# Probabilities times values in 64-column halves for every tile, and a new static order of all items

**Profile.** One profiled execution on the slowest core, in us unless ns is written; L12 is line 12 of the kernel. 1 busy time (PEld: TensorE's weight loads), 2 busy tenths in 40 slices (PEclk: granted clock), 3 DMA queues, 4 the chain that ended last, 5 costly groups with the idle time before them and its releaser, 6 DMA issues.

```text
span 124.4 us, 3067 instructions; the slowest of 8 cores (123.1 to 124.4 us)
## 1 busy us (share of the span) xinstructions
PE 112.0 (90%) x1054; PEld 90.2 (73%) x1054; DVE 85.4 (69%) x243; ACT 89.7 (72%) x220; POOL 75.7 (61%) x75
## 2 busy tenths in 40 slices
PE   6975898998999989999999999989989899889880
PEld 4643567786798778689867788878768787778760
DVE  1467999999674695669947964597796037463882
ACT  4177357999789598754999699859937958966340
POOL 0200999999994999656988783489799400130200
PEclk9999999999999999999999999999999999999999
DMA  3899984030000000300000003000000030000011
GB/s 59 184 262 317 310 251 152 14 84 1 8 0 0 5 0 0 86 0 5 0 3 8 0 0 75 13 5 0 0 5 0 0 86 0 5 3 0 0 42 42
DMA packets 3742, 6.30 MB, mean 51 GB/s; under 512 B 542, under 2 KB 1694, under 8 KB 3728
## 3 DMA queue, kind: packets, MB, share of 16 engines
q1 hardware_dynamic: 3728, 6.12, 18.2%
HBM read 4.79 MB, written 0.26 MB: 41 GB/s over the span
## 4 chain that ended last, share of the span: by engine, by line
PE 60%; DVE 17%; issue 7%; DMA 6%; ACT 4%; SPq 1%; POOL 1%; DVEq 1%; POOLq 0%; ACTq 0%
PE psum L1055 6%; PE psum L1107 6%; DMA rotate_sb<-in_rotate 6%; PE psum L1036 6%; PE psum L1015 4%; PE psum L1116 4%; PE psum L928 4%; PE psum L1046 4%; PE psum L1001 3%; PE psum L931 3%; PE psum L929 3%; PE psum L989 3%; DVE kb L764 2%; PE psum L1006 2%; ACT oT L587 2%
## 5 line engine op out<-in xcount | busy, mean ns | idle before, releaser
L429 POOL TENSOR_TENSOR rstd<-var_eps,minus_half 128x1 f32<-128x1 f32 x12 | 6.6, 552 | 25.1 <-DVE var_eps L686 25.0
L571 ACT ACTIVATE prob<-psum,nmax 128x128 f32<-128x128 f32 x64 | 17.8, 377 | 0.5 <-DVE nmax L771 0.3
L449 POOL TENSOR_TENSOR q_rnorm<-q_ssq_c,minus_half 128x8 f32<-128x8 f32 x8 | 13.2, 1646 | 4.1 <-DVE q_ssq_c L745 4.1
L468 POOL TENSOR_TENSOR ka<-ka,kb 128x512 f32<-128x512 f32 x8 | 10.2, 1277 | 7.3 <-DVE kb L764 7.3
L1107 PE MATMUL psum<-hnT,w_sb 128*114 128x128 f32 (+1 forms) x96 | 13.8, 276 | 0.0
L443 POOL TENSOR_TENSOR k_rnorm<-k_ssq_c,minus_half 128x8 f32<-128x8 f32 x8 | 13.2, 1644 | 0.6 <-DVE k_ssq_c L732 0.6
L928 PE MATMUL psum<-wqkv_hi,hT_hi 128*128 128x512 f32 x24 | 11.5, 480 | 1.0 <-DVE hT_lo L715 0.5
L587 ACT ACTIVATE oT<-psum 128x512 f32<-128x512 f32 x8 | 4.8, 598 | 10.5 <-PE psum L1046 10.4
L1107 PEld LDWEIGHTS psum<-hnT,w_sb 128*114 128x114 f32 (+1 forms) x96 | 11.8, 178 | 0.6 <-issue 0.3
L607 ACT ACTIVATE gl<-psum,b_sb 114x128 f32<-114x128 f32 (+1 forms) x24 | 8.5, 367 | 5.0 <-PE psum L1107 4.8
L455 POOL TENSOR_TENSOR qa<-qa,qb 128x512 f32<-128x512 f32 x8 | 10.2, 1272 | 3.0 <-DVE qb L755 3.0
(11 more groups left out here) (125 smaller groups left out, 313.1 us busy)
## 6 DMA issues: line engine op xcount, KB each, us to landing
wqkv_sb<-in_wqkv SPq DMA_DIRECT2D x6, 256.0 KB, 10.2
v_mid<-v_sb SPq DMA_DIRECT2D x8, 130.0 KB, 2.3
w_sb<-in_w SPq DMA_DIRECT2D x1, 682.0 KB
wo_sb<-in_wo SPq DMA_DIRECT2D x1, 512.0 KB, 9.9
late_sb<-in_late SPq DMA_DIRECT2D x1, 450.5 KB, 9.1
decode_sb<-in_decode SPq DMA_DIRECT2D x1, 448.0 KB, 8.1
rotate_sb<-in_rotate SPq DMA_DIRECT2D x1, 384.0 KB, 7.2
w_sb<-in_w SPq DMA_DIRECT2D x1, 342.0 KB
```

What stands on the lines that cost most here:

```text
L449: pool.tensor_tensor(q_rnorm[:, n % NT, :], q_ssq_c[:, n % 2], minus_half[:], ALU.pow).then_inc(q_rnorm_ready, 1)
L571: ins = act.activation(prob[:, n % 2, e, j * P:(j + 1) * P], S[e][:, j * P:(j + 1) * P], ACT.Exp, bias=nmax[:, n % 2, e, j:j + 1])
```

**Timings so far.**

| what | value |
|---|---|
| time, median of 3 runs | 125.75 us (125.73 to 125.75) |
| the profiled execution's own time | 126.49 us |
| span in that execution, slowest core | 124.4 us (cores: 123.1 to 124.4) |
| TensorE busy (PE) | 112.0 us, 90% of the span |
| ScalarE busy (ACT) | 89.7 us, 72% |
| VectorE busy (DVE) | 85.4 us, 69% |
| GpSimd busy (POOL) | 75.7 us, 61% |
| chain that ended last | PE 60%, DVE 17%, issue 7%, DMA 6%, ACT 4% |

**Reference program.**

```python
def local_attention(q, k, v):
    # w = n // 64 windows; each looks at its own window and the one before it
    bk, bv = (look_around(bk), look_around(bv))
    sim = jnp.einsum('bhwid,bhwjd->bhwij', bq, bk)
    mask = (i < j) | (i > j + WINDOW) | (j == -1)
    sim = jnp.where(mask, -jnp.finfo(sim.dtype).max, sim)
    attn = jax.nn.softmax(sim, axis=-1)
    out = jnp.einsum('bhwij,bhwjd->bhwid', attn, bv)
...
for l in range(DEPTH):      # DEPTH = 2
    x = _layer(x, ...)      # attention, then x + (a * gelu(g)) @ w2
return x_in + tanh(...) * silu(x)
```

**Change tried.** The branch for a first tile goes away. Each head's product is now two matmuls of 64 columns of the transposed probabilities for every tile; for a first tile both take the same values. In addition, the whole table `ORDER` is written anew: the same items in the same numbers for each engine, in other places. Below are the kernel's new lines and those rows of the table that changed by more than a few places, or that concern the product.

```diff
 ORDER = {
...
-        "apply_values": [181, 223, 278, 345, 401, 460, 495, 529],
-        "output": [204, 241, 299, 365, 425, 476, 508, 546],
+        "apply_values": [177, 220, 278, 342, 401, 459, 493, 532],
+        "output": [198, 237, 303, 364, 422, 477, 507, 548],
...
-        "exp_table": [190],
-        "round_weights": [31, 37, 55, 139, 145, 215],
+        "exp_table": [199],
+        "round_weights": [30, 34, 58, 211, 214, 259],
...
-        "tanh": [192, 205],
+        "tanh": [352, 567],
...
-        "silu_tanh": [556, 573, 588, 593],
+        "silu_tanh": [521, 564, 588, 593],
...
-        "half_answer": [566, 567, 583, 594],
-        "gated_sum": [572, 577, 591, 595],
+        "half_answer": [523, 568, 578, 594],
+        "gated_sum": [528, 574, 591, 595],
...
-        "split_weights": [219, 237, 272],
+        "split_weights": [215, 261, 275],
...
-        "add_b2": [259, 301, 334, 389, 488, 491, 531, 564],
+        "add_b2": [222, 271, 345, 421, 488, 518, 522, 565],
...
 }
...
                         w = pT[:, n % 2, e, j * P:(j + 1) * P]
-                        if t == 0:
-                            ins = pe.matmul(o, w, v_sb[:, u, h, :], start=True, stop=True)
-                        else:
-                            pe.matmul(o[0:WIN], w[:, 0:WIN], v_mid[:, s, h, :], start=True, stop=True)
-                            ins = pe.matmul(o[WIN:P], w[:, WIN:P], v_sb[:, u, h, :], start=True, stop=True)
+                        first = v_mid[:, s, h, :] if t else v_sb[:, u, h, :]
+                        pe.matmul(o[0:WIN], w[:, 0:WIN], first, start=True, stop=True)
+                        ins = pe.matmul(o[WIN:P], w[:, WIN:P], v_sb[:, u, h, :], start=True, stop=True)
                 ins.then_inc(ov_ready, 1)
```

More of the change, by code:

```diff
@@ L75 @@
[L75 to L90, removed]
-        "tanh": [192, 205],
-        "o_copy": [199, 239, 295, 359, 417, 473, 505, 543],
-        "norm_copy": [224, 280, 335, 392, 461, 524, 538, 571],
-        "gelu": [245, 251, 255, 287, 298, 300, 346, 353, 362, 406, 409, 419, 499, 500, 507, 536, 545, 547, 549, 555,
@@ L95 @@
-        563, 578, 581, 586],
-        "silu_tanh": [556, 573, 588, 593],
[L97 to L109, removed]
-        "dec_add": [136, 200],
[L111 to L115, removed]
@@ L116 @@
-        "hidden": [248, 253, 257, 290, 302, 304, 351, 360, 367, 411, 418, 422, 501, 506, 509, 540, 548, 550, 553,
-        562, 570, 580, 585, 590],
-        "ffn_add": [263, 310, 373, 426, 518, 561, 575, 592],
-        "half_answer": [566, 567, 583, 594],
-        "gated_sum": [572, 577, 591, 595],
-        "inverse_std": [15, 27, 85, 96, 218, 269, 325, 379, 448, 516, 530, 560],
-        "split_weights": [219, 237, 272],
-        "k_sum": [57, 151, 178, 252, 286, 371, 435, 478],
-        "k_inverse": [101, 140, 191, 243, 319, 364, 427, 468],
@@ L125 @@
[L125 to L128, removed]
-        "add_b2": [259, 301, 334, 389, 488, 491, 531, 564],
-        "inverse_sums": [187, 229, 283, 349, 405, 465, 497, 533],
-        "norm_values": [189, 230, 288, 352, 407, 467, 498, 535],
-        "o_transpose": [197, 234, 292, 356, 414, 470, 502, 541],
@@ L133 @@
-        "split_first": [36, 44, 77],
+        "keep_busy": [1, 2, 3, 4, 5, 6, 7, 8, 9, 11, 12, 13, 15, 17, 18, 19, 22, 23, 25, 27, 28, 29, 36, 37, 38, 40,
+        44, 45, 47, 48, 49, 52, 53, 55, 56, 57, 74, 75, 80, 82, 86, 87, 90, 97, 98, 101, 107, 120, 125, 128],
+        "x_transpose": [24, 35, 100, 119, 262, 315, 377, 428],
+        "k_project": [42, 67, 132, 207, 268, 322, 392, 445],
+        "q_project": [50, 83, 121, 150, 272, 327, 387, 439],
+        "dec_tokens": [61, 143],
+        "dec_query": [63, 141],
@@ new lines @@
+        "v_project": [91, 108, 167, 243, 298, 380, 432, 471],
+        "dec_scores": [77, 159],
+        "dec_transpose": [104, 175],
+        "q_transpose": [102, 148, 192, 240, 319, 374, 430, 479],
+        "dec_context": [115, 183],
+        "k_transpose": [126, 161, 203, 264, 332, 391, 450, 489],
+        "scores": [135, 170, 210, 285, 344, 402, 463, 494],
+        "p_transpose_even": [155, 189, 236, 316, 378, 434, 481, 515],
+        "p_transpose_odd": [164, 194, 250, 330, 384, 442, 484, 526],
@@ new lines @@
+        "apply_values": [177, 220, 278, 342, 401, 459, 493, 532],
+        "output": [198, 237, 303, 364, 422, 477, 507, 548],
+        "shift": [205, 258, 310, 371, 438, 509, 520, 556],
+        "norm_transpose": [218, 276, 329, 389, 457, 525, 536, 570],
+        "up": [226, 234, 249, 281, 292, 295, 336, 340, 357, 395, 398, 412, 486, 490, 503, 531, 539, 544, 546, 554,
+        560, 575, 577, 580],
+        "down": [254, 307, 365, 417, 511, 558, 571, 589],
+        "keep_busy_late": [541, 583, 584, 587],
@@ new lines @@
+        "exp_table": [199],
+        "round_weights": [30, 34, 58, 211, 214, 259],
+        "token_shift": [26, 39, 105, 123, 265, 317, 379, 433],
+        "k_square": [46, 113, 138, 217, 274, 350, 399, 458],
+        "dxw_copy": [65, 151],
+        "q_square": [54, 89, 127, 174, 280, 331, 394, 444],
+        "dq_copy": [68, 144],
+        "dec_masks": [62],
+        "v_copy": [103, 133, 172, 253, 314, 385, 441, 492],
+        "win_masks": [78],
+        "dec_exps": [95, 171],
+        "dpT_copy": [111, 178],
@@ new lines @@
+        "q_copy": [116, 153, 201, 256, 328, 382, 446, 483],
+        "k_copy": [131, 165, 206, 270, 337, 396, 456, 491],
+        "exps_even": [147, 182, 225, 309, 368, 426, 475, 510],
+        "exps_odd": [158, 188, 229, 324, 373, 435, 478, 513],
+        "p_copy_even": [162, 197, 244, 320, 388, 449, 485, 524],
+        "p_copy_odd": [169, 209, 266, 335, 390, 452, 487, 529],
+        "tanh": [352, 567],
+        "o_copy": [193, 235, 297, 360, 418, 472, 504, 545],
+        "norm_copy": [221, 279, 333, 393, 460, 527, 540, 573],
@@ new lines @@
+        "gelu": [242, 248, 252, 286, 294, 300, 343, 347, 361, 406, 407, 416, 497, 498, 506, 538, 547, 549, 551, 557,
+        569, 579, 582, 586],
+        "silu_tanh": [521, 564, 588, 593],
+        "in_stats": [10, 14, 76, 79],
+        "in_norm": [20, 32, 94, 106],
+        "hT_rest": [31, 71, 114, 130, 267, 321, 383, 436],
+        "tables": [43, 247],
+        "k_rope": [51, 122, 157, 233, 277, 362, 420, 461],
+        "k_sums": [84, 117, 163, 230, 302, 353, 404, 467],
+        "k_clip": [93, 129, 179, 238, 304, 358, 425, 473],
@@ new lines @@
+        "q_sums": [64, 109, 149, 195, 283, 334, 397, 447],
+        "dec_bias": [69, 154],
+        "q_clip": [70, 112, 152, 212, 289, 338, 403, 451],
+        "q_rope": [59, 96, 139, 190, 290, 339, 400, 455],
+        "dec_max": [88, 166],
+        "dec_inverse": [134, 185],
+        "dec_add": [136, 200],
+        "max_even": [142, 176, 219, 296, 359, 415, 470, 502],
+        "max_odd": [146, 180, 223, 313, 370, 431, 474, 505],
+        "x_add": [204, 241, 308, 367, 427, 480, 517, 555],
+        "ffn_stats": [208, 263, 318, 375, 440, 512, 530, 559],
@@ new lines @@
+        "ffn_norm": [216, 273, 326, 386, 453, 519, 534, 566],
+        "hidden": [245, 251, 255, 288, 301, 305, 348, 356, 366, 409, 413, 419, 499, 500, 508, 542, 550, 552, 553,
+        561, 572, 581, 585, 590],
+        "ffn_add": [260, 311, 372, 424, 516, 563, 576, 592],
+        "half_answer": [523, 568, 578, 594],
+        "gated_sum": [528, 574, 591, 595],
+        "inverse_std": [16, 21, 81, 92, 213, 269, 323, 381, 448, 514, 533, 562],
+        "split_weights": [215, 261, 275],
+        "k_sum": [60, 137, 173, 239, 284, 369, 437, 465],
@@ new lines @@
+        "k_inverse": [99, 145, 187, 246, 312, 363, 429, 476],
+        "q_inverse": [72, 124, 168, 224, 291, 341, 411, 454],
+        "q_sum": [66, 110, 160, 202, 299, 349, 405, 462],
+        "q_norm": [85, 140, 181, 232, 306, 355, 423, 469],
+        "k_norm": [118, 156, 196, 257, 325, 376, 443, 482],
+        "add_b2": [222, 271, 345, 421, 488, 518, 522, 565],
+        "inverse_sums": [184, 227, 282, 346, 408, 464, 495, 535],
+        "norm_values": [186, 228, 287, 351, 410, 466, 496, 537],
@@ L134 @@
+        "o_transpose": [191, 231, 293, 354, 414, 468, 501, 543],
+        "split_first": [33, 41, 73],
 }
```

**After the run.** New time over old: 0.9908, so faster.

| what | before | after |
|---|---|---|
| time, median | 125.75 us (6 runs, 125.73 to 128.13) | 124.56 us (6 runs, 124.24 to 125.23) |
| ratio after to before | | 0.9908, 95% interval 0.9881 to 0.9935 |
| profiled execution: own time | 126.49 us | 124.5 us |
| profiled execution: slowest core's span | 124.4 us | 122.5 us |
| spans of the eight cores | 123.1 to 124.4 us | six at 120.7 to 121.1, two at 122.5 us |

The kernel became 1.19 us faster, where 2.15 us were forecast.

A forecast was written before the change was run, and what follows sets the result against it. TensorE was taken to bound the kernel where the change acts. 125.75 us less 2.80 for the halved products plus 0.5 lost gave 123.45, rounded up to 123.6 us for the new order's risk; range 122.6 to 125.0 us.

The forecast's parts named there:

- TensorE bounds the kernel where the products of the first tiles lie, and they lie on the chain.: Between 31 and 78 us TensorE is busy 23.43 of 24.00 and 22.67 of 23.00 us; first-tile products on the chain.
- A product in halves takes 1.09 us like those of the second tiles, and 2.80 us leave TensorE.: First tiles' four products on TensorE: 4 x 1.09 = 4.36 us in place of 7.16, freeing 2.80 us.
- About 0.5 us of it is lost in the last, looser stretch.: Last 25 us, a chain through VectorE and GpSimd with gaps: the last product's gain may go in a wait, 0.5 us.
- The new order gets no term beyond 0.15 us of rounding up.: Tanh items leave the first attention, part of the final sum comes earlier: no term; 123.45 us rounded up to 123.6.
- The strongest way to the other side: the order eats the gain by waits on TensorE.: 595 items placed anew; an engine held at a waiting item holds all behind it: 126.2 us; chance of slower 0.08.
- The 126.2 us: The kernel's time if waits on TensorE from the new order ate the gain; slower had a chance of 0.08.
- the four waits: Four waits of some 0.8 us each on TensorE, from an order fitting the real durations worse than the old.

**Why the direction was right and the size was not.**

The main cause: multiplying the first tiles' probabilities in two halves of 64 columns took 2.4 to 2.5 us off every core, and the new order of the items gave about 1.2 us of it back, mostly because it left TensorE idle for longer near the start, and on some cores the clock then fell to 1.2 GHz for some 3.4 us. (A filler, below, is a matmul on zeros that only keeps TensorE busy; an input transpose is one of the first items that wait for loaded data.) The time went from 125.75 to 124.56 us; with the halves alone in the old order it was 123.33 us, with the new order alone 126.95 us.

- **TensorE bounds the kernel where the products of the first tiles lie, and they lie on the chain.** Right. TensorE is busy for 22.52 of 23.00 us from 55 to 78 us after the change too, and the cores that kept their clock ended at 120.7 to 121.1 us, where those of before ended at 123.1 to 124.4.
- **A product in halves takes 1.09 us like those of the second tiles, and 2.80 us leave TensorE.** Right in kind, a little high in size. The four take 1.08, 1.08, 1.09 and 1.09 us. The undivided ones took 1.74, 1.73, 1.73 and 1.81 us from start to start on a core of before, 2.7 us more; the forecast had taken the last one's record of 1.97 us, which reaches past the start of the next item. That both halves read the same values made no difference.
- **About 0.5 us of it is lost in the last, looser stretch.** Too much. From the first product to the end the core took 91.2 us before (31.9 to 123.1) and 88.7 after (32.1 to 120.8), so 2.5 us of the 2.7 arrived. The two misses partly cancel: 2.80 - 0.5 = 2.30 us were forecast for the halves, and 2.5 us measured.
- **The new order gets no term beyond 0.15 us of rounding up.** This is the step that failed. It looked at where the tanh items went, and not at where the filler matmuls went. The table of the change shows neither row of them; the edit put four of them between the first two input transposes in place of seven. On the slowest core TensorE was then idle for 1.59 us there, and had a granted clock of 0.50 from 9 to 11 us, which made its first product begin at 33.8 us in place of 32.0 to 32.4. Of the six executions of the changed kernel five had two or three such cores, and the slowest of eight cores is what is timed. Moving three fillers in the old order in the same way, with nothing else changed, made it 127.09 us in place of 125.81; filling the stretch in the new order with 17 of them made it 123.22 us, with no core at the lower clock near the start in four executions. The forecast's range reached far enough for the 124.56 us, but not on account of this: no fall of the clock stood in it.
- **The strongest way to the other side: the order eats the gain by waits on TensorE.** The place was right and the mechanism wrong. The new order holds nobody up in the middle: with the halves, the products of the first tiles started within 0.05 us of each other in either order. Where no core's clock fell early, the new order with seven or 17 fillers took 123.16 to 123.47 us, as the old one did (123.21 to 123.38). So what it cost, it cost mostly through the clock. The 126.2 us also left out the 0.5 us that the forecast itself held for lost; with it the four waits give 126.65 us.

That the longer idle stretch raises the chance of a fall is shown by moving three fillers: in the earlier executions, 23 of 112 cores fell with four fillers and 4 of 128 with seven. In a smaller set, later and on another chip, it was 3 of 24 with four, 3 of 56 with seven and 0 of 32 with 17; that 17 rule the fall out is likely from this and not shown. The stretch isn't enough by itself: with the halves in the old order and four fillers, a core with the same 1.59 us idle kept its full clock. Where the clock fell, TensorE had mostly been idle ahead of the first transpose too (0.32 and 0.53 us on the two cores of the profiled execution after the change). Of the traced cores with four or seven fillers, seven of eight with 0.28 us or more there fell, and one of the 48 others. The two orders have as many fillers ahead of the first transpose; which cores are idle there is not explained. That the clock's state depends on the moment at which it is judged, and that one kernel gives different counts of slow matmuls from run to run, is what the Trainium skill says in "TensorE: Matmul & The Clock Gate", section "What's actually happening"; the runs here fit that, as the same kernel had zero to three such cores in an execution.

The clock is not the whole cost. One execution of the changed kernel, of 125.23 us, had its slowest core at 123.3 us with a clock of 0.999; no trace of it is at hand. With the undivided product in the new order, two cores ended at 124.5 and 124.8 us with a mean clock of 0.994, above that of every core that fell early. The first of them is traced: its clock was full until 122 us, and its first product began at 33.2 us in place of 31.6 to 32.4. The kernel before had such a core too, at 124.4 us with a clock of 1.000. The cause of these stays open.

**What to carry to other kernels.**

When a whole schedule is written anew, compare the first microseconds too, and there the items that do no work: how many fillers stand in each wait on a load or on another engine. With eight cores timed by the slowest, an idle stretch that lets the clock fall on one core in five is paid for in most executions (13 of 17 with four fillers). Filling it until TensorE waited for 0.2 us in place of 1.2 to 1.6 cost nothing here and is worth a try. And where a stationary operand of 128 columns is streamed by few rows (65 here), and TensorE is the bound, try two halves of 64 columns: they overlapped, and the product took 1.08 in place of 1.73 us.

**What the runs showed of the hardware that was not expected.**

- Two matmuls of 64 columns each were faster than one of 128 with the same work: the pairs followed each other every 0.06 us, the undivided records every 0.11 us. The weight loads went from 0.192 us for 128 columns to 0.138 us for 64, by the medians.
- On two cores the granted clock fell to 0.50 at 8.2 and 7.7 us and came back at about 11.6 and 11.1 us, while TensorE was busy without a break from 7.7 us on. On the first of them the fall came half a microsecond after the idle time, in the midst of work; on the second it came as the work resumed. It cost either core 1.6 us.
- Fillers are cheap: 17 in place of four ahead of the second input transpose let it start at 7.33 to 7.77 us on seven cores, against 7.46 to 7.84, and at 8.04 us on one, which ended no later for it (120.8 us).
